# Clearing a DRAM scratch in seven pieces during attention instead of in one piece before a recurrence

**Profile.** One profiled execution on the slowest core, in us unless ns is written; L12 is line 12 of the kernel. 1 busy time (PEld: TensorE's weight loads), 2 busy tenths in 40 slices (PEclk: granted clock), 3 DMA queues, 4 the chain that ended last, 5 costly groups with the idle time before them and its releaser, 6 DMA issues. The chain is left out here.

```text
span 4053.9 us, 180960 instructions
## 1 busy us (share of the span) xinstructions
PE 3743.7 (92%) x76056; PEld 2554.3 (63%) x76056; DVE 2979.2 (73%) x14317; ACT 1785.1 (44%) x6272; POOL 352.1 (9%) x654
## 2 busy tenths in 40 slices
PE   7999468999999999999999999999999999999885
PEld 5677445666666666666666666666666666666553
DVE  4878645777777777777777777777777777777645
ACT  1211333444444444444444444444444444444434
POOL 2111000000000000000000000000000000000144
PEclk9979789999999999999999999999999999999998
DMA  2111499000000000000000000000000000000223
GB/s 70 33 36 59 148 153 38 3 6 6 6 6 6 6 6 6 6 6 6 6 6 6 6 6 6 6 6 6 6 6 6 6 6 6 6 6 5 67 56 99
DMA packets 153884, 94.67 MB, mean 23 GB/s; under 512 B 51748, under 2 KB 144676, under 8 KB 153092
## 3 DMA queue, kind: packets, MB, share of 16 engines
q1 hardware_dynamic: 148548, 73.97, 9.3%
q0 software_dynamic: 4544, 9.35, 0.7%
HBM read 49.82 MB, written 33.46 MB: 21 GB/s over the span
## 5 line engine op out<-in xcount | busy, mean ns | idle before, releaser
L1188 PE MATMUL psum<-room,h_parts 128*32 128x384 f16 x65536 | 2840.8, 327 | 99.9 <-DVE h_parts L1317 45.3
L1188 PEld LDWEIGHTS psum<-room,h_parts 128*32 128x32 f16 x65536 | 1872.6, 97 | 1004.5 <-DVE h_parts L1317 334.8
L1279 DVE STREAM_TRANSPOSE turned<-psum 128x128 f32<-128x128 f32 x1024 | 311.7, 304 | 581.1 <-PE psum L1188 581.0
L1381 ACT ACTIVATE r_by<-gates 128x32 f32<-128x32 f32 x1024 | 253.8, 248 | 923.8 <-DVE gates L1258 923.7
L1305 DVE TENSOR_TENSOR_SCAN state<-w_by,h_terms 128x128 f32<-128x128 f32 x1024 | 435.5, 425 | 140.8 <-ACT h_terms L1387 1.3
L1390 ACT ACTIVATE h_parts<-state 128x32 f16<-128x32 f32 x1024 | 283.1, 276 | 503.4 <-DVE state L1305 503.4
L870 DVE CUSTOM_DVE_ANT_0 products<-routes 128x128 f32<-128x128 f32 x1855 | 479.4, 270 | 3.7 <-PEq L1126 1.6
L1297 DVE TENSOR_TENSOR_SCAN pre_n<-r_by,n_terms 128x96 f32<-128x96 f32 x1024 | 366.4, 358 | 27.4 <-ACT r_by L1381 1.9
L1258 DVE TENSOR_TENSOR gates<-turned 128x32 f32<-128x32 f32 x2048 | 362.9, 177 | 0.0
L1289 DVE STREAM_TRANSPOSE n_terms<-psum 128x128 f32<-128x128 f32 x1024 | 336.1, 328 | 0.0
L1387 ACT ACTIVATE h_terms<-pre_n 128x32 f32<-128x32 f32 x1024 | 270.0, 264 | 124.9 <-DVE pre_n L1297 2.4
(11 more groups left out here) (237 smaller groups left out, 2724.7 us busy)
## 6 DMA issues: line engine op xcount, KB each, us to landing
xs_room<-in_L_ffn_gru_w_hh_dram SPq DMA_DIRECT2D x16, 1536.0 KB, 7.0
pairs_scratch<-zero_row SPq DMA_DIRECT2D x1, 17280.0 KB, 112.9
room<-pairs_scratch SPq DMA_DIRECT2D x78, 64.5 KB, 1.8
bias_win<-xn_scratch SPq DMA_DIRECT2D x64, 64.0 KB, 2.3
room<-outs_scratch SPq DMA_DIRECT2D x32, 128.0 KB, 2.4
room<-in_L_attn_x_dram SPq DMA_DIRECT2D x8, 256.0 KB, 5.4
x_scratch<-room SPq DMA_DIRECT2D x8, 256.0 KB
xn_scratch<-room SPq DMA_DIRECT2D x8, 256.0 KB
```

Source lines behind the costliest of these rows:

```text
L1188: last = nc.tensor.matmul(psum[32 * j:32 * j + 32, bank_of(k, half), 0:3 * P], h_parts[:, q, c, :], w_hh_s[:, s, half, 4 * c + j, :, :].re ...
L1279: nc.vector.transpose(turned[:, half, 0, :], gate_bank(k, half, 0)).then_inc(r_turned[half], 1)
```

**Starting point.**

- three executions: 4034.24, 4049.34, 4072.63 us; median 4049.34
- the profiled execution: 4055.67 us, of it the span 4053.9 us
- busy in the span: PE 3743.7 us (92%), DVE 2979.2 (73%), ACT 1785.1 (44%), POOL 352.1 (9%)
- DMA: 94.67 MB, 153884 packets; 51748 of them under 512 bytes
- the clear's DMAs: 17280 KB (one) and 67.5 KB each (two)

**Computes.**

```python
x = x + _layernorm(_L0_attn_ref(_layernorm(x, axis=-1), ...), axis=-1)
x = x + _layernorm(_L0_ffn_ref(_layernorm(x, axis=-1), ...), axis=-1)

# in _L0_ffn_ref: 512 steps that need one another
xw = hidden_states @ gru_w_ih.T
def step(h, xw_t):
    hw = h @ gru_w_hh.T
    ...
    h_new = (1.0 - z) * n + z * h
    return (h_new, h_new)
_, hs = jax.lax.scan(step, h0, jnp.swapaxes(xw, 0, 1))
routing = jnp.swapaxes(hs, 0, 1).reshape(B, S, E, D)
...
top_v, top_i = jax.lax.top_k(scores, TOP_K)      # 2 of 8 experts a token
for e in range(E):
    out = out + cw[:, e:e + 1] * _mlp(xf, gate_w[e], up_w[e], down_w[e])
```

**Patch.**

`spare_tag` becomes a tile of its own and is filled by POOL in block 1. The clear is issued in block 2, by the new helper `clear(at, n)`: n blocks of zeros, and the n tags of each partition. The first piece, 42 blocks, stands behind the loads ahead of the loop; six pieces of 38 blocks stand at the end of the rounds b = 0 to 5, each behind that round's `load_hh`. Round 6 is split off and has none. The first `place_rows` waits for the 14 transfers. To make room, `products`, into which DVE writes products that nobody reads, moves into `exprT`, and `pair_rows` moves to the start of `bias_win`.

```diff
+    FILLS = B - 1
+        spare_tag = sb("spare_tag", [P, ALL_ROWS // P], U32)
+                nc.gpsimd.iota(spare_tag[:, :], pattern=[[P, ALL_ROWS // P]], base=2 * TOK, channel_multiplier=1)
...
-                with sp.Fori(0, B - 1) as b:
+                blocks = ALL_ROWS // P
+                fill = blocks // FILLS
+                pairs_by_block = pairs_dram.rearrange("(r p) c -> p r c", p=P)
+
+                def clear(at, n):
+                    sp.dma_start(pairs_by_block[:, bass.ds(at, n), 0:C],
+                                 zero_row[:, :].unsqueeze(1).to_broadcast([P, n, C])).then_inc(cleared_rows, 16)
+                    sp.dma_start(pairs_by_block[:, bass.ds(at, n), C:C + 1].bitcast(U32),
+                                 spare_tag[:, bass.ds(at, n)].unsqueeze(2),
+                                 allow_slow_non_contiguous=True).then_inc(cleared_rows, 16)
+
+                clear((FILLS - 1) * fill, blocks - (FILLS - 1) * fill)
+                with sp.Fori(0, B - 2) as b:
+                    store(b)
+                    sp.wait_ge(max_read, b + 1)
+                    load_hh(sp, 0, b + 1).then_inc(max_in[0], 16)
+                    clear(b * fill, fill)
+                with sp.Fori(B - 2, B - 1) as b:
                     store(b)
                     sp.wait_ge(max_read, b + 1)
                     load_hh(sp, 0, b + 1).then_inc(max_in[0], 16)
...
-        products = sb("products", [P, 4, P])
+        products = exprT[:, 0:4 * P].rearrange("p (k d) -> p k d", k=4)
...
-        spare_tag = old_bias[:, 0:ALL_ROWS // P].bitcast(U32)
-        pair_rows = old_bias[:, 272:272 + 4 * ROW_LEN].rearrange("p (m s c) -> p m s c", m=2, s=2)
+        pair_rows = old_bias[:, 0:4 * ROW_LEN].rearrange("p (m s c) -> p m s c", m=2, s=2)
...
-                nc.gpsimd.iota(spare_tag, pattern=[[P, ALL_ROWS // P]], base=2 * TOK, channel_multiplier=1)
...
             if m == 0:
-                pool.wait_ge(cleared_rows, 16 * 3)
+                pool.wait_ge(cleared_rows, 16 * 2 * FILLS)
...
-                sp.dma_start(pairs_dram.rearrange("(r p) c -> p r c", p=P)[:, :, 0:C],
-                             zero_row[:, :].unsqueeze(1).to_broadcast([P, ALL_ROWS // P, C])).then_inc(cleared_rows, 16)
-                half = ALL_ROWS // P // 2
-                for lo, hi in ((0, half), (half, ALL_ROWS // P)):
-                    sp.dma_start(pairs_dram.rearrange("(r p) c -> p r c", p=P)[:, lo:hi, C:C + 1].bitcast(U32),
-                                 spare_tag[:, lo:hi].unsqueeze(2), allow_slow_non_contiguous=True).then_inc(cleared_rows, 16)
                 for m in range(NT - 2):
                     load_rows(sp, m)
```

More of the change, by code:

```diff
@@ L133, in sandwich @@
         bias_in = sem("bias_in")
+        cleared_rows = sem("cleared_rows")
         zeroed = sem("zeroed")
@@ L758, in sandwich @@
         old_bias = bias_win[:, :, :, :].rearrange("p t h k -> p (t h k)")
-        spare_tag = old_bias[:, 0:ALL_ROWS // P].bitcast(U32)
-        pair_rows = old_bias[:, 272:272 + 4 * ROW_LEN].rearrange("p (m s c) -> p m s c", m=2, s=2)
-        assert ALL_ROWS // P <= 272
+        pair_rows = old_bias[:, 0:4 * ROW_LEN].rearrange("p (m s c) -> p m s c", m=2, s=2)
         old_spread = spread[:, :, :].rearrange("p j c -> p (j c)")
@@ L793, in sandwich @@
         tile_row = late(1, 2, max(SLOTS)).bitcast(U32)
-        cleared_rows = sem("cleared_rows")
         routed = sem("routed")
```

**Effect.** The kernel now needs 1.1% less time.

The changed kernel is faster by about 1%: over 8 executions of each, the recorded ratio of its time to the time of before is 0.9887, 95% interval 0.9858 to 0.9916. The medians are 4014.81 us (3993.70 to 4025.93) and 4048.13 us (4033.95 to 4072.63). Their plain quotient is 0.9918, just outside that interval, so the size is known only as 0.8 to 1.4%. Its profiled execution took 4007.58 us, its span is 4005.8 us, against 4055.67 and 4053.9.

The account below looks back on a forecast made before the run. The recurrence was taken as the bound, its first tile slowed by instructions late beside the clear. -54.0 + 7.9 + 1.0 - 0.3 = -45.4 us, from 4049.34 to 4004 us, range 3985 to 4032.

Parts of the forecast that it names:

- The first tile: Recurrence's first 16 steps: 155.5 us beside the clear against 100.0 in the next; gain 54.0 us, 1.5 us staying.
- both parts of the loss: First tile of the recurrence: 38.8 us of more idle time on PE and 16.7 us of lower clock.
- The step that no row proved: First tile: instruction packets stand among the clear's packets, PE runs dry, and its gaps bring its clock down; 55.5 us.
- the cold start: Recurrence's first tile slow for a cause of its own, the clear already hidden; 4058 us, chance 0.05.
- The length of a piece: Clear during attention: 38 blocks take 21.5 us, ending 28.5 us after the slab's issue on SP's queue.
- the last piece's wait: End of the attention's step 6: DVE waits for stores queued behind the piece, +7.9 us, bounds +3 and +12.
- the cover: Attention rounds 0 to 4: 13 us between x2's store landing and DVE asking for it, so pieces cost nothing.
- The attention's instructions: Pieces could starve the attention of instruction packets: +1 us for all, between 0 and 16.
- (c): The slowness moves with the clear: attention loses the 55.5 us again, plus 7.9; 4058 us, chance 0.05.
- (d): Recurrence's first tile slow from a cold start, so the change only costs 7.9 + 1; 4058 us, chance 0.05.
- (b): Part of the gain fails or is given back: first-tile clock, attention's instructions or last piece; 4019 to 4030 us, chance 0.16.
- (e): More than summed: the last piece at the attention's end costs nothing, -53; 3996 us and less, chance 0.04.

Follow-up runs that it names:

- e7: Changed kernel plus three extra writes of zeros in the recurrence: from 8 partitions, in 29 short pieces, from one partition; one execution, 4146.86 us.
- e4: Changed kernel with round 5's piece moved ahead of the loop and a second, scratch piece after each in rounds 0 to 4; one execution, 4054.76 us.
- e1: Changed kernel plus four extra writes to unread scratch tensors mid-recurrence: zeros, tags, long runs, a short piece of zeros; one execution, 4073.86 us.
- e6: Changed kernel with all its tiles, but the clear issued in one piece as the recurrence begins, as before; ratio 0.9984 to the kernel before.
- e0_after: The changed kernel as it is, run again in a later comparison, 6 executions; ratio 0.9903 to the kernel before.
- e10_after_again: The changed kernel once more, on a third chip; ratio 0.9857 to the kernel before, median 4020.71 us.
- e11_no_last_again: Changed kernel without round 5's piece, its 38 blocks put ahead of the loop, run a second time; ratio 0.9824 to before, median 4005.54 us.

**Why the prediction was right, and where it was not.**

- **The first tile.** Its loss was put at 55.5 us and the gain at 54.0; 52.4 us were measured in the profiled execution. The start kept 103.1 - 99.8 = 3.3 us and not 1.5. The "issue" waits fell from 40.7 to 1.5 us and the clock rose with them, so that both parts of the loss came back, as taken. The step that no row proved, instructions late beside the clear, is shown by e7, where the packets stop before PE does, and by e4, where no packets are needed and PE isn't held up; e1 rules out the cold start, and e6 shows that the move alone makes the gain. How a data write holds the packets back was not predicted and stays open.
- **The length of a piece and the last piece's wait.** Predicted: DVE goes on at 419.6, 7.9 us late. Measured: 420.53, after a wait of 6.7 us; step 6 itself had ended 2 us later than before, and in e0_after and e10_after_again, the same kernel, the wait is 9.6 and 9.9 us. The last piece's tags landed 27.6 to 30.8 us after the slab's issue, where 28.5 was worked out. SP itself was kept for 14.09 us by issuing the tags and for 8.79 us by issuing the store of x2, which the prediction left out. No other round had a wait for a store, as predicted, and e4 shows that the cover was about as large as worked out.
- **The attention's instructions.** Taken as +1 us with 16 as the bound: nothing is seen. The reason given (slow use of instructions; three packets in 95 us against 16 in 145 is 3.5 times as long for each, not four) was right in direction. The price of a late packet, 2.6 us as a mean, was no sound bound: e7 shows single ones of 28 us.
- **A term that was missing.** `spare_tag` as a tile of its own was costed only for its iota. It, the shift that it brings, or the new place of `pair_rows` makes the steady tiles 0.17 us faster, 5.2 us in all. The sum of -45.4 stands beside -48.1 us measured between the two profiled spans: 1.6 us too much gain in the first tile, 1.2 us too little cost ahead of it (9.8, where 7.9 + 1.0 - 0.3 stood), and 5.2 + 0.3 us of gain that the sum didn't have. That the two spans can be compared so closely is luck: each has one stretch at half clock in the attention.
- **The size.** 1.12% less was forecast, 1.13% was measured by the ratio, and that these agree so closely is luck. The median of 4014.81 us lies 11 us above the forecast of 4004, inside the range. The medians alone give -33 us and the ratio -46 us, and the same kernel stood at 0.9903 and 0.9857 in its two later comparisons; the sum can't be confirmed more finely than that.
- **The rivals.** (c), the slowness moving with the clear, and (d), a cause of the first tile's own, are out by e4 and e1. Of (b) nothing came: the clock in the first tile was 0.98 and the last piece's wait 6.7 us. (e) is out by that wait, though something else gave the 5.2 us.

**What to carry to other kernels.**

The straight-line code of this recurrence is fed by DMA, and a long write held it up although no engine was waiting for its data; look for waits on "issue" and a fallen clock beside a busy DMA queue. Before moving such a write, cut it: pieces that land within some 5 us, each issued after the last has landed, cost 0 to 4 us in all where one long one cost 52 to 65 us. When transfers are moved into another stage, look at what is queued behind them on the same queue; here the price was paid where that stage is shortest.

**What the runs showed of the hardware that was not expected.**

- A slower write is not a milder one: the same 29696 rows cost 38.6 us from 128 partitions (103.2 us of writing) and 107 us from 8 (some 350 us). One partition's 928 KB kept every instruction packet away for 35 us and held PE for 28.0 us at once.
- Bursts are free up to a length: 8 blocks (1024 rows of 512 bytes, some 5 us) 0 us, 16 blocks 0.8 us, 38 blocks 4 to 5 us each.
- In the attention PE's granted clock stands at its lower level, 1.2 GHz, for some 37 us at a time, at no fixed place and not in each execution, while PE is busy without a gap. This came once in the profiled executions of before and of the changed kernel, three times in that of e0_after (below, from stretches that hold them), and never in those of e10_after_again and e11_no_last_again. A sequence then takes some 58 us where others take 44. Executions of one kernel spread by 30 to 50 us, and these stretches, at some 14 us each, can explain a good part of it: the changed kernel took 4038.5 us with three (e0_after) and 3992.7 us with none (e10_after_again, another chip).

```profile
120.00:161.00 41.00, 41.00 (x170) 34.59 (x170) 20.01 (x52) 2.77 (x4) 6.25 (x8) 0.54 0.03 7
180.00:220.00 40.00, 40.00 (x158) 33.32 (x158) 18.97 (x54) 2.77 (x4) 4.00 (x5) 0.53 0.69 55
370.00:411.00 41.00, 41.00 (x167) 34.32 (x167) 18.69 (x46) 2.48 (x3) 5.60 (x7) 0.54 0.67 60
```
